# Extra waits of GpSimd on TensorE's progress, before scatters and before result stores

**Profiler page.** One profiled execution on the slowest core, in us unless ns is written; L12 is line 12 of the kernel. 1 busy time (PEld: TensorE's weight loads), 2 busy tenths in 40 slices (PEclk: granted clock), 3 DMA queues, 4 the chain that ended last, 5 costly groups with the idle time before them and its releaser, 6 DMA issues.

```text
span 868.9 us, 17059 instructions
## 1 busy us (share of the span) xinstructions
PE 706.1 (81%) x4988; PEld 616.4 (71%) x4988; DVE 492.5 (57%) x1679; ACT 324.0 (37%) x872; POOL 548.3 (63%) x558
## 2 busy tenths in 40 slices
PE   5689797988888796867699998999888988970395
PEld 3567676767676675744487897999788988960385
DVE  2337878787777777655756662554334443430285
ACT  2224233333424242213044564665534464420032
POOL 0000177777777777676777777777777777777241
PEclk9898989897979796769689997999978898895598
DMA  8202041414141313111354444445435344411695
GB/s 199 77 0 90 13 142 59 144 62 143 59 143 58 134 55 107 51 58 51 103 154 113 112 121 121 119 112 133 117 99 129 96 115 111 108 41 51 261 408 217
DMA packets 89950, 97.47 MB, mean 112 GB/s; under 512 B 21837, under 2 KB 73781, under 8 KB 89860
## 3 DMA queue, kind: packets, MB, share of 16 engines
q1 hardware_dynamic: 67043, 58.45, 23.8%
q0 software_dynamic: 20992, 36.74, 12.5%
q10 hardware_dynamic: 1824, 1.19, 0.5%
HBM read 55.02 MB, written 42.34 MB: 112 GB/s over the span
## 4 chain that ended last, share of the span: by engine, by line
PE 39%; DVE 21%; issue 14%; POOL 10%; DMA 6%; SPq 5%; ACT 2%; POOLq 0%; ACTq 0%; DVEq 0%
POOL y_dram L452 10%; PE fc L1128 3%; PE fa L1203 3%; SPq L393 3%; DMA y_dram<-arena 3%; PE pb L1153 3%; PE pa L1153 2%; PE fb L1128 2%; PE ba L1133 2%; DMA arena<-y_dram 2%; PE ba L1349 2%; PE fb L1370 2%; PE fa L1133 2%; DVE arena L708 2%; PE fc L1370 2%
## 5 line engine op out<-in xcount | busy, mean ns | idle before, releaser
L433 POOL DMA_INDIRECT rows_dram<-rows x256 | 257.3, 1005 | 98.0 <-issue 77.0
L452 POOL DMA_INDIRECT y_dram<-arena x272 | 266.4, 979 | 82.9 <-issue 73.8
L424 POOL TENSOR_TENSOR rstd<-var_eps,minus_half 128x2 f32<-128x2 f32 (+1 forms) x24 | 24.4, 1015 | 133.6 <-DVE var_eps L650 133.6
L607 ACT ACTIVATE arena<-weights 128x176 f32 x384 | 99.1, 337 | 12.0 <-DVE arena L1013 11.4
L1128 PE MATMUL fb<-arena 128*128 128x128 f32 x384 | 53.6, 283 | 14.1 <-DVE arena L708 13.6
L1128 PEld LDWEIGHTS fb<-arena 128*128 128x128 f32 x384 | 48.7, 195 | 20.5 <-DVE arena L708 13.1
L1067 DVE TENSOR_TENSOR arena<-ba,arena 128x512 f32<-128x512 f32 x34 | 23.5, 692 | 68.0 <-DMA y_dram<-arena 59.2
L1128 PEld LDWEIGHTS fc<-arena 128*128 128x128 f32 x384 | 50.9, 200 | 15.3 <-ACT arena L511 7.8
L596 ACT ACTIVATE arena<-fb 88x512 f32<-88x512 f32 x39 | 23.1, 593 | 94.9 <-PE fc L1370 81.3
L1067 DVE TENSOR_TENSOR arena<-bb,arena 128x512 f32<-128x512 f32 x34 | 23.5, 692 | 61.4 <-DMA y_dram<-arena 56.6
L1128 PE MATMUL fc<-arena 128*128 128x128 f32 x384 | 54.8, 288 | 3.8 <-ACT arena L511 2.5
(11 more groups left out here) (297 smaller groups left out, 1487.4 us busy)
## 6 DMA issues: line engine op xcount, KB each, us to landing
arena<-y_dram SPq DMA_DIRECT2D x16, 1024.0 KB, 12.0
arena<-rows_dram SPq DMA_DIRECT2D x192, 76.0 KB
weights<-experts SPq DMA_DIRECT2D x16, 608.0 KB
arena<-rows_dram SPq DMA_DIRECT2D x128, 38.0 KB
y_dram<-arena POOLq DMA_INDIRECT x272
rows_dram<-rows POOLq DMA_INDIRECT x256, 2.3
xc<-x_chan SPq DMA_DIRECT2D x8, 256.0 KB, 3.9
x_res<-x_tok SPq DMA_DIRECT2D x8, 256.0 KB, 3.1
```

Of the source, the lines that this page charges most:

```text
L433: pool.indirect_dma_start(rows_dram, bass.IndirectOffsetOnAxis(ap=slot_of(a)[:, i, k:k + 1], axis=0), rows[:, NT * a + i, :], None).then_i ...
L452: pool.indirect_dma_start(y_dram, bass.IndirectOffsetOnAxis(ap=go_to[:, t:t + 1], axis=0), y_sb[q % YRING][:, i, :], None, bounds_check=B ...
L607: ins = act.activation(w_here[n % 2][:, (parts(q) * i + h) * 2 * I:(parts(q) * i + h + 1) * 2 * I], weights[:, bass.ds(at[i], 2 * I)], ACT ...
```

**Old kernel.**

- median of 3 runs: 872.54 us
- the profiled execution's own time: 870.74 us
- its span: 868.9 us
- PE busy: 706.1 us (81%)
- DVE busy: 492.5 us (57%)
- POOL busy: 548.3 us (63%)
- ACT busy: 324.0 us (37%)

**Reference program.**

```python
x = layernorm(x + attention(x))                  # 8 batches of 512 tokens
logits = x @ gate_w.T                            # 64 experts, in 8 groups
rw = route(logits)                               # 8 experts per token, with weights
expert_out = [silu(x @ Wg[e].T) * (x @ Wu[e].T) @ Wd[e].T for e in range(64)]
routed = einsum("eth,te->th", expert_out, rw)
shared = silu(x @ Sg.T) * (x @ Su.T) @ Sd.T
out = layernorm(x + routed + shared)
```

**Patch.** Before each quad's stores GpSimd also waits until TensorE has done the gate and up products of three steps later. Before every fourth scatter it also waits for the TensorE operation that stands last in the order at 15 places or more before the scatter's place. Nothing else is changed.

```diff
+BEHIND = 15
...
+            def pe_step(a, op):
+
+                if op[:4] == "proj":
+                    return S.qkv_mm, NT * a + int(op[4]) + 1
+                if op[:4] == "invt":
+                    return S.invt_mm, (LEVELS - 2) * a + int(op[4])
+                if op[:3] == "inv":
+                    return S.inv_mm, (LEVELS - 1) * a + int(op[3])
+                if op[0] == "z":
+                    return S.z_mm, (LEVELS - 1) * a + int(op[1])
+                return {"kt": S.kt_mm, "kbt": S.kbt_mm, "at": S.at_mm, "aa": S.a_mm, "xk": S.xk_mm, "cs": S.cs_mm, "ts": S.sd_mm,
+                        "tr": S.tr_mm, "to": S.ont_mm, "wo": S.wo_mm, "x1t": S.x1t_mm, "logits": S.logit_mm,
+                        "rank": S.rank_mm}[op], a + 1
+
+            PE_STEPS = [f"proj{i}b" for i in range(NT)] + [f"{m}{k}" for m in ("z", "inv") for k in range(1, LEVELS)]
+            PE_STEPS += [f"invt{k}" for k in range(1, LEVELS - 1)]
+            PE_STEPS += ["kt", "kbt", "at", "aa", "xk", "cs", "ts", "tr", "to", "wo", "x1t", "logits", "rank"]
+            pe_slots = sorted((a * CYCLE + AT[op], a, op) for a in range(B) for op in PE_STEPS)
+
             def scatter(a, n):
                 i, k = n // TOPK, n % TOPK
+                if n % 4 == 0:
+
+                    sem, value = pe_step(*[s for s in pe_slots if s[0] <= a * CYCLE + SPREAD[n] - BEHIND][-1][1:])
+                    pool.wait_ge(sem, value)
                 if n == 0:
...
             for q in range(QUADS):
+
+                pool.wait_ge(S.gu_mm, min(STEP_OF[q] + 4, LAST))
                 pool.wait_ge(S.go_done, q + 1)
                 pool.wait_ge(S.ye_done, STEP_OF[q] + 1)
```

**After the run.** Run time stayed within half a per cent, up by 0.46%.

The kernel with the change takes 876.65 us (median of 14 runs, 873.83 to 878.78), the kernel before 872.57 us beside it (14 runs, 870.74 to 874.58). The ratio is 1.0046, with a 95% interval of 1.0031 to 1.0061: about 4.1 us slower. The profiled execution took 875.95 us, its span is 874.1 us, that of before 868.9 us: 5.2 us more.

A forecast was written before the change was run, and what follows sets the result against it. GpSimd's stores were taken to set the time to the last store. Overlapping waits at quads 8, 14 and 15 reach 4.68 us, with 0.2 for hand-over 4.9, none given back: 877.4 us, between 875.0 and 879.5.

The forecast's parts named there:

- The mechanism: From the last scatters to the last store: any real wait before a store moves the last store by its whole length.
- GpSimd has no slack between its stores: Stores' part: 272 stores of 979 ns, idle only about 0.3 us each; one quad takes 5.13 us, nothing waited for.
- One step more than TensorE has surely done when the quad's result is ready: Before each quad's stores: the product asked for, three steps later, is one step beyond what TensorE has surely done.
- The size of quad 8's wait: Stores of quad 8: held from 501.45 until quad 11's product ends at 504.51, so GpSimd loses 3.06 us.
- the hand-over: Between the end of the awaited product and the store's start: 0.2 us, added to the 4.68 us of waits.
- Quads 14 and 15: Stores waiting for the products of quads 17 and 18: loss grows to 3.39 us, then 4.68 us in all.
- its last 1.6 us: The part from quads 14 and 15, which raise the loss from quad 8's 3.06 us to 4.68 in all.
- Waits overlap and do not add: Stores of quads 8, 14 and 15: waits overlap to 4.68 us; behind quad 15 the wait has long been met.
- The scatter waits cost nothing: First part: operation waited for lies about 4.6 us back, GpSimd has slack of 1.09 us or more; nothing counted.

**Why the prediction was right, point by point.**

The prediction was 877.4 us against 872.5 before, 4.9 us slower; measured were 4.1. The mechanism was right. That the sum came so near is partly luck: one of its terms was too small, another was not lost in the changed kernel's trace.

**The main cause.** The waits in front of the stores hold GpSimd at a few quads near the start of the stores' part, where it has caught up with TensorE; behind them GpSimd has no slack, so the last store and the end move by as much. With the store waits alone the kernel takes 1.0051 times the time of before (876.67 us), with the scatter waits alone 0.9998 times (872.19 us), and with everything 1.0046 times (876.65 us, against 872.57). In the changed kernel's trace the only gaps before a store above 0.4 us are those of quads 4, 6 and 8, 3.06, 2.21 and 2.35 us where 0.30 is usual. What costs is how late a wait is met, and not that it is there: with a wait before every quad, but for the product of one step less, the kernel took 1.0002 times the time of before (872.92 us; interval 0.9987 to 1.0017).

**GpSimd has no slack between its stores: right.** It stores a quad in 5.13 us, and the 272 stores have no other gap than 0.30 us in the profile of before. In the changed kernel the three waits add 6.72 us, its stores began 1.52 us earlier, and the last one started 5.18 us later. The span ends 60.6 us after the last store's start in both, so nothing was given back in the tail.

**"One step more than TensorE has surely done when the quad's result is ready": it is two.** By TensorE's order, before the down product of a step it has done the gate and up products of the next step only. In the trace of before the weighting of quad 8 ended at 500.41, quad 10's up product at 501.43 and quad 11's, which the change asks for, at 504.51. The prediction's sum goes by these times and not by the count, so it does not suffer.

**The size of quad 8's wait: the hand-over was too small.** Quad 8 now waits for quad 11's up product; the prediction had 3.06 us for that, plus 0.2 for the hand-over. In the changed kernel a store starts 0.77 to 0.78 us after the modelled end of the matmul that releases it, three times out of three. In the trace of before that product ended at 504.51, which would make 504.51 + 0.78 = 505.29 against a start at 501.45: 3.84 us. The modelled end need not be the real one. The Trainium skill says so in the page Perfetto Trace Analysis, section Tensor Engine Instruction: the end that the profiler reports for a matmul is computed from its size, and the semaphore's update comes after the writes to PSUM have been acknowledged. But that can be only a small part of the 0.78 us: in the changed kernel the product that quad 8 waits for ends at 505.92, GpSimd's queue goes on to the store at 506.0, and the store starts at 506.70.

**Why the median moves by about 4.1 us.** The old wait, on VectorE's weighting of quad 8, is itself nearly binding. A store that had to wait for a weighting started 0.84 us behind its end, with the scatter waits alone and with store waits from quad 16 on. By that the old wait released quad 8 at 500.41 + 0.84 = 501.25 in the trace of before, where it started at 501.45, and at 501.82 + 0.84 = 502.66 in the changed kernel's, where it started at 506.70. VectorE's timeline has that weighting, before and after the change:

```profile
499.72 0.69 DVE L1067 TENSOR_TENSOR arena<-ba,arena 128x512 f32<-128x512 f32 x1
```

```profile
501.13 0.69 DVE L1093 TENSOR_TENSOR arena<-ba,arena 128x512 f32<-128x512 f32 x1
```

The new release lies 4.04 us behind the old one in both, and 4.04 to 4.05 us in each of the six other kernels traced. In seven of the eight executions GpSimd, storing without a gap from its first store on, would have come to quad 8 before the old release or with it, so there this wait costs, or would cost, the whole distance; in the trace of before it comes 0.2 us later and would lose 3.84. The medians differ by 4.08 us. That is an agreement of an estimate with a figure that is itself known to about 1.3 us either way, and no run tests it alone. With one step less the same distance is 0.96 us (in the trace of that kernel quad 10's product ended at 503.00 and quad 8's weighting at 501.98), and 0.42 was measured.

**Quads 14 and 15: right that they can hold GpSimd, wrong that they did.** The prediction took its last 1.6 us from them and so arrived at 4.9 us. With a hand-over of 0.78 in place of 0.2 the same rows of before would have given 5.5 us, since quad 15 would have been held until 542.08 + 0.78 = 542.86 instead of starting at 537.40. In the changed kernel these waits were met: quad 15's turn came at 542.6 and its product was ready at 541.55. GpSimd was 5.2 us later there than in the trace of before, and that alone would not quite have been enough: TensorE was also 1.3 us earlier, although it had been 1.4 us later at quad 11. Between the up products of quads 11 and 18 the trace of before has 37.57 us, that of the changed kernel 34.85, and the six others between 33.03 and 35.57. So the prediction took this term from the slowest of eight executions. In that stretch TensorE waits for rows that a DMA loads, 3.89 us before the change and 2.41 after; its timelines:

```profile
527.18 1.08 PE L1133 MATMUL fa<-const,arena 128*128 128x128 f32 x4 [3.89 <-DMA arena<-rows_dram]
```

```profile
526.10 0.63 PE L1159 MATMUL fa<-const,arena 128*128 128x128 f32 x4 [2.41 <-DMA arena<-rows_dram]
```

The prediction had also not looked at quad 4, which had started 0.17 us behind its new release in the trace of before (480.89 against 478.92 + 1.02 + 0.78 = 480.72), nor counted quad 6. These two waits move the last store no further, since quad 8's comes after them. With waits before quads 14 and 15 alone, GpSimd waited there instead (1.66 + 1.17 us) and the kernel took 1.0037 times the time of before. With the waits of quads 0 to 8 alone it took 1.0041 times.

**Waits overlap and do not add: right, and it holds further than was said.** Three separate subsets cost 0.41, 0.37 and 0.35%, all the store waits together 0.51%, each known to about 0.2%. The prediction held that behind quad 15 the wait has long been met. Alone, the waits from quad 16 on cost 1.0035: 2.02 us at quad 16 and 0.67 at quad 17, and none from 18 on. In the changed kernel they are met, with 3.1 us to spare at quad 16 and 2.4 at quad 17: the earlier waits have made GpSimd late.

**The scatter waits cost nothing: right.** In the changed kernel's trace none of the scatters' idle time is put down to TensorE, so the operation asked for is done when the scatter's turn comes. They have idle time of 97.6 us with the waits and 98.0 without, nearly all of it the usual gap and the wait for the first rows.

**Left open.** Between single executions, when GpSimd's first store comes, when TensorE reaches quad 11 and how long it takes from there to quad 18 differ by some us (456.85 to 461.86, 503.48 to 509.02 and 33.03 to 37.57 over eight profiled runs). What moves them was not tried. It is why one pair of traces shows 5.2 us where the medians show 4.1: TensorE reached quad 11 1.41 us later, and the last store came another 3.77 us later behind it.

**What to carry to other kernels.**

An engine without slack pays in full for a wait that is real only once, at the place where it is closest to the engine that it waits for; so go through the first rounds one by one and don't judge by the steady state. Take the release of the old wait, the engine's own arrival and the release of the new wait from the same trace: the new wait costs at that place what lies between the later of the first two and the third, 4.04 us here with three steps and 0.96 with two. A distance that comes from one execution can be off by more than the effect looked for: quad 15's wait was 5.5 us by one trace and was not real in the next. Waits that hold back the same engine behind the same producer don't add up, so removing one of them may show nothing while another takes its place.

**What was not expected of the hardware.**

A store released by a matmul started 0.77 to 0.79 us behind the matmul's modelled end, and one released by VectorE 0.84 us behind its end, while a store that waits for nothing starts 0.30 us after the one before it. Nearly all of that time lies behind the wait, in GpSimd. The queue instruction in front of quad 8's store came at 506.0 in the changed kernel, within 0.1 us of the product's end (505.92), and the store started at 506.70. With the scatter waits alone it came at 499.7, the weighting had ended at 499.55, and the store started at 500.39. So in both 0.7 us pass from the queue instruction to the store:

```profile
L478 POOLq MOVE  x1: 29/29/29, 506.0 to 506.0; - x1
```

```profile
L477 POOLq MOVE  x1: 29/29/29, 499.7 to 499.7; - x1
```

(The view is that of one line in a short window: operation and count, shortest, median and longest ns, and the first and last start.) GpSimd's queue also runs ahead of its execution. In the kernel before, the first queue instruction of the stores' line is at 445.4 us and the first store at 460.3, with eleven scatters started between:

```profile
L452 POOLq MOVE  x272: 29/29/35, 445.4 to 792.6; - x136
L452 POOL DMA_INDIRECT y_dram<-arena x272: 978/979/1007, 460.3 to 808.3; - x136
```

So a wait that the queue meets some us late is hidden while operations already queued are still executing: in the changed kernel the first of these queue instructions came at 450.9 and the first store was not late. The Trainium skill's page Perfetto Trace Analysis, section DMA Instruction — SWDGE (GPSIMD), describes an instruction as pushed into a wait queue, with the sequencer then free for the next one; the 14.9 us between the two rows agree with a queue ahead of the execution. Where a wait was real the queue instruction came only after the product's end (506.0 against 505.92), so there the queue itself had stood at the wait.
